# Maxima of the first three heads computed beside the last two context batches, in an eight-core layer-block kernel

### Which function is being tuned?

```python
x = x + jnp.tanh(g_xattn[0]) * _L0_xattn_ref(_layernorm(x, axis=-1), ctx_1024, ctx_1024, ...,
                                             mask_BxS2_bf0, fside_SxS2_0, Wq, bq, Wk, bk, Wv, bv, Wo, bo)
...
# _L0_xattn_ref: B, T, E = 8, 256, 128; S = 1601; H = 16; D = 8
q = (query @ Wq.T + bq).reshape(B, T, H, D).transpose(0, 2, 1, 3)
k = (key @ Wk.T + bk).reshape(B, S, H, D).transpose(0, 2, 1, 3)
v = (value @ Wv.T + bv).reshape(B, S, H, D).transpose(0, 2, 1, 3)
scores = jnp.einsum('bhtd,bhsd->bhts', q, k) * scale
scores = scores + attn_mask[None, None, :, :]
scores = jnp.where(pad, -jnp.inf, scores)
probs = jax.nn.softmax(scores, axis=-1)
out = jnp.einsum('bhts,bhsd->bhtd', probs, v)
return out.transpose(0, 2, 1, 3).reshape(B, T, E) @ Wo.T + bo
```

### What was edited?

Three heads' pieces (24) are computed inside the preparation, twelve in each of the last two batches (`nb` 6 and 7): one after each of the four key matmuls, two after each of the four value steps. They use banks `psT[1]` and `psT[2]`, and the values of these batches the two banks `psO` and `psT[0]` instead of four. In `attend0` the loop begins at head 0, with pieces three heads ahead instead of four (`AHEAD0` 2). The attention mask is loaded behind the context tiles of batches 6 and 7, and the untransposed context before them; its statistics move from batch 6 to batch 5. A key load of 17 rows becomes one of 16 and one of 1. The second key group is loaded in the preparation as well. The clamp of the fill values, and the tanh of the gates, move into `attend0`. A smaller buffer (`pad16`) now lies over `q32`. `row_max0`, `negative_max0` and `give_max0` are the former `row_max`, `negative_max` and `give_max`, moved out of `attend0`.

```diff
+EARLY0 = 3
+GROUP_LOADS = 16 * 18
...
-        for row, count in ((0, AGAIN), (AGAIN, D0)):
+        for row, source, count in ((0, 0, PAD_ROW), (PAD_ROW, PAD_ROW, 1), (AGAIN, 0, D0)):
             sp.dma_start(w.keys[p0 + row:p0 + row + count, k0:k0 + 4, c0:c0 + n],
-                         w.kd[b, 0:count, h0:h0 + 4, PIECE_AT[j]:PIECE_AT[j] + n]).then_inc(w.group_loaded[g % KEPT0], 16)
+                         w.kd[b, source:source + count, h0:h0 + 4, PIECE_AT[j]:PIECE_AT[j] + n]).then_inc(w.group_loaded[g % KEPT0], 16)
...
+def piece_bank(m, p):
+
+    return m.psT[1 + p % 2] if p < 8 * EARLY0 else m.psT[p % 3]
+
+
+def forward0(nc, pe, m, w, n, i):
+
+    buf, hh, p = n // 4 % KEPT0, n % 4, 8 * n + i
+    if i == 0 and n % 4 == 0:
+        pe.wait_ge(w.group_loaded[buf], GROUP_LOADS * (n // 4 // KEPT0 + 1))
+    depth = 2 if p < 8 * EARLY0 else 3
+    if p >= depth:
+        pe.wait_ge(w.a_read, p - depth + 1)
+    t, j = i // 4, i % 4
+    r, o = slice(64 * (j % 2), 64 * (j % 2) + 64), j // 2 * BANK
+    half = w.queries[r, buf, hh, :].rearrange("p (s t) -> p s t", t=TT)[:, :, t]
+    nc.tensor.matmul(piece_bank(m, p)[:, 0:PIECE[j]], half, w.keys[r, 4 * buf + hh, o:o + PIECE[j]],
+                     start=True, stop=True).then_inc(w.a_full, 1)
...
+    TWO_BANKS = 6
+
+    def early_pieces(nb, q, beside_keys):
+        first = 12 * (nb - TWO_BANKS) + (q if beside_keys else 4 + 2 * q)
+        return range(first, first + (1 if beside_keys else 2)) if nb >= TWO_BANKS else ()
...
+        def value_bank(nb, q):
+            return w.banks[q] if nb < TWO_BANKS else [m.psO, m.psT[0]][q % 2]
...
+                sp.dma_start(ctx[:, :, :], dram["ctx"]).then_inc(ctx_loaded, 16)
+                load(6)
+                load(7)
                 for t in range(TT):
                     sp.dma_start(w.attn_mask[:, t, :], dram["attn_mask"][:, t, :]).then_inc(attn_loaded, 16)
-                load(6)
-                load(7)
-                sp.dma_start(ctx[:, :, :], dram["ctx"]).then_inc(ctx_loaded, 16)
                 sp.wait_ge(rows_stored, 16 * 4)
                 sp.wait_ge(const_loaded, 16 * 5)
                 sp.wait_ge(keys_stored[0], 32)
                 load_queries0(sp, w, 0)
                 load_keys0(sp, w, 0)
-                sp.dma_start(w.filling[:, :, :], dram["mask_fill"]).then_inc(x_loaded[0], 16)
+                sp.dma_start(w.filling[:, :, :], dram["mask_fill"]).then_inc(w.filling_loaded, 16)
                 sp.dma_start(m.packs["later_pack"][:, :], dram["later_pack"]).then_inc(first_loaded, 16)
+                load_queries0(sp, w, 1)
+                load_keys0(sp, w, 1)
+                for n in range(EARLY0):
+                    give_max0(sp, w, n)
...
+                        early_forwards(early_pieces(nb, q, True))
+
+                def early_forwards(pieces):
+                    for p in pieces:
+                        if p == 0:
+                            pe.wait_ge(v_taken, 4 * TWO_BANKS)
+                        forward0(nc, pe, m, w, p // 8, p % 8)
+
+
+                def values(nb, q):
+                    if nb >= TWO_BANKS:
...
+                        pe.wait_ge(v_taken, 4 * nb + q - (nb > TWO_BANKS or q > 0))
...
                     keys(nb)
-                    values(nb)
+                    for q in range(4):
+                        values(nb, q)
+                        early_forwards(early_pieces(nb, q, False))
...
-                act.wait_ge(first_loaded, 16 * 2)
-                nc.scalar.activation(m.gates[:, :], m.gates[:, :], ACT.Tanh).then_inc(s.tanh, 1)
-                act.wait_ge(s.tanh, 1)
...
+                        early_maxima(early_pieces(nb, q, True))
+
+                def early_maxima(pieces):
+                    for p in pieces:
+                        if p == 0:
+                            dve.wait_ge(attn_clamped, 1)
+                        row_max0(nc, dve, m, w, p // 8, p % 8)
+                        if p % 8 == 1 and p > 8:
+                            negative_max0(nc, dve, w, p // 8 - 1)
...
                     keys(nb)
+                    for q in range(4):
+                        early_maxima(early_pieces(nb, q, False))
+                    if nb == 5:
+                        context_moments()
+                        context_statistics()
                     if nb in (1, 2):
...
-                pool.wait_ge(x_loaded[0], 32)
-                nc.gpsimd.tensor_scalar(w.filling[:, :, :], w.filling[:, :, :], FAR, -FAR, ALU.min, ALU.max
-                                        ).then_inc(attn_clamped, 1)
-                pool.wait_ge(attn_clamped, 2)
+                pool.wait_ge(attn_clamped, 1)
...
-        AHEAD0 = 3
-        ITERATIONS = range(-AHEAD0 - 1, HEADS + 2)
+        AHEAD0 = 2
+        ITERATIONS = range(HEADS + 2)
...
+                    if EARLY0 <= it + AHEAD0 < HEADS:
+                        give_max0(sp, w, it + AHEAD0)
...
+                act.wait_ge(w.pack_loaded, 16 * 2)
+                nc.scalar.activation(m.gates[:, :], m.gates[:, :], ACT.Tanh).then_inc(s.tanh, 1)
                 fill_first(0)
...
+                pool.wait_ge(w.filling_loaded, 32)
+                nc.gpsimd.tensor_scalar(w.filling[:, :, :], w.filling[:, :, :], FAR, -FAR, ALU.min, ALU.max
+                                        ).then_inc(w.attn_clamped, 1)
+                pool.wait_ge(s.tanh, 1)
```

More of the change, by code:

```diff
@@ L191, in block_attention0 @@
         w.ctx_rows_stored = s.sem("c1_rows_stored")
+        w.junk, w.top = sb("a0_junk", [P, 3, PIECE[0]], F16), sb("a0_top", [P, 2, TT, 4])
+        w.lowest = sb("a0_lowest", [P, 4, TT], F16)
+        w.a_full, w.a_read, w.max_done = (s.sem(f"a0_{n}") for n in ("a_full", "a_read", "max_done"))
+        w.max_stored = [s.sem(f"a0_max_stored{i}") for i in range(2)]
         w.group_loaded = [s.sem(f"a0_group_loaded{i}") for i in range(KEPT0)]
@@ L222, in load_queries0, with row_max0, negative_max0, give_max0 @@
                          w.qd[source:source + count, h0:h0 + 4, b * T:(b + 1) * T]).then_inc(w.group_loaded[g % KEPT0], 16)
+def piece_bank(m, p):
[12 more added lines that the diff above has]
+                     start=True, stop=True).then_inc(w.a_full, 1)
+def row_max0(nc, dve, m, w, n, i):
+    t, j, p = i // 4, i % 4, 8 * n + i
+    dve.wait_ge(w.a_full, p + 1)
+    nc.vector.tensor_tensor_reduce(w.junk[:, p % 3, 0:PIECE[j]], piece_bank(m, p)[:, 0:PIECE[j]],
+                                   w.attn_mask[:, t, PIECE_AT[j]:PIECE_AT[j] + PIECE[j]], 1.0, LOWEST, ALU.add, ALU.max,
+                                   w.top[:, n % 2, t, j:j + 1]).then_inc(w.a_read, 1)
+def negative_max0(nc, dve, w, n):
+    dve.wait_ge(w.a_read, 8 * n + 8)
+    if n >= 4:
+        dve.wait_ge(w.max_stored[n % 2], 32 * (n // 2 - 1))
+    nc.vector.tensor_reduce(w.lowest[:, n % 4, :], w.top[:, n % 2, :, :], AX.X, ALU.max, negate=True).then_inc(w.max_done, 1)
+def give_max0(sp, w, n):
+    buf, hh = n // 4 % KEPT0, n % 4
+    sp.wait_ge(w.max_done, n + 1)
+    if n >= 2:
+        sp.wait_ge(w.max_stored[n % 2], 32 * (n // 2))
+    for p0 in (0, 64):
+        r = p0 + MAX_ROW
+        sp.dma_start(w.queries[r:r + 1, buf, hh, :].rearrange("o (p t) -> o p t", t=TT),
+                     w.lowest[:, n % 4:n % 4 + 1, :]).then_inc(w.max_stored[n % 2], 16)
 def prepare0(nc, m, s, dram, w):
@@ L238, in prepare0 @@
     mask_loaded = s.sem("p0_mask_loaded")
+    w.filling_loaded, w.attn_clamped, w.pack_loaded = x_loaded[0], attn_clamped, first_loaded
     mask_step, cleared, q_done = (s.sem(f"p0_{n}") for n in ("mask_step", "cleared", "q_done"))
     ZEROED = 2
+    TWO_BANKS = 6
+    def early_pieces(nb, q, beside_keys):
+        first = 12 * (nb - TWO_BANKS) + (q if beside_keys else 4 + 2 * q)
+        return range(first, first + (1 if beside_keys else 2)) if nb >= TWO_BANKS else ()
     per_round = HALVES0 // MASK_ROUNDS
@@ L253, in prepare0 @@
         qst = sb("p0_qst", [P, 2, TOK], F16)
-        pad8, pad16 = sb("p0_pad8", [B, KW], U8), sb("p0_pad16", [B, KW], F16)
+        pad8, pad16 = sb("p0_pad8", [B, KW], U8), q32[0:B, :, :].rearrange("p a c -> p (a c)").bitcast(F16)[:, 0:KW]
         columns, rows32 = sb("c1_columns", [P, 2, SC]), sb("c1_rows32", [2 * SC, P])
@@ L325, in keys @@
                                          start=True, stop=True).then_inc(k_full, 1)
[L328 to L338, removed]
+                        early_forwards(early_pieces(nb, q, True))
[7 more added lines that the diff above has]
+                        pe.wait_ge(v_taken, 4 * nb + q - (nb > TWO_BANKS or q > 0))
+                    elif nb == 1:
+                        pe.wait_ge(q_taken, q + 1)
+                    elif nb > 1:
+                        pe.wait_ge(v_taken, 4 * (nb - 1) + q + 1)
+                    for i, c in enumerate(chunks_of(q)):
+                        o, r = PIECE_AT[q] + i * P, rows(c)
+                        ins = nc.tensor.matmul(value_bank(nb, q)[0:r, i * P:(i + 1) * P], ctxT[nb % 3][:, o:o + r],
```

(64 more changed lines are left out.)

### What does the profiler show before the change?

How to read it: one execution, slowest core, us unless ns; L and a number is a source line. 1 busy time by engine, 2 the same in 40 slices (tenths; PEclk the granted TensorE clock), 3 DMA queues, 4 the chain that set the end, 5 groups by cost and what they waited for, 6 DMA issues and landing times. The chain is left out here.

```text
span 1106.5 us, 28672 instructions; the slowest of 8 cores (1100.4 to 1106.5 us)
## 1 busy us (share of the span) xinstructions
PE 977.1 (88%) x10912; PEld 466.6 (42%) x10912; DVE 896.5 (81%) x3123; ACT 761.9 (69%) x1079; POOL 221.4 (20%) x194
## 2 busy tenths in 40 slices
PE   5875999999999999999999999987363688999967
PEld 3651333333333333333333333336142355556646
DVE  6735899999999999999999999926897677775316
ACT  3541799999999999999999999973250154445432
POOL 2112011211000000000000000001342187788830
PEclk9875799999999999999999999997566689999979
DMA  8872111212111111111111111002600302212010
GB/s 237 239 266 92 23 41 39 53 39 47 25 23 28 23 26 24 25 27 22 27 24 25 26 22 28 9 1 68 243 1 0 74 21 56 66 26 51 2 53 6
DMA packets 79495, 58.80 MB, mean 53 GB/s; under 512 B 43588, under 2 KB 70934, under 8 KB 78973
## 3 DMA queue, kind: packets, MB, share of 16 engines
q1 hardware_dynamic: 76765, 49.09, 17.7%
q10 hardware_dynamic: 2592, 7.87, 1.8%
HBM read 40.74 MB, written 8.57 MB: 45 GB/s over the span
## 5 line engine op out<-in xcount | busy, mean ns | idle before, releaser
L737 ACT ACTIVATE a_probs<-psS 128x1024 f32<-128x1024 f32 (+2 forms) x512 | 427.9, 861 | 44.6 <-PE psS L653 41.5
L784 DVE CUSTOM_DVE_ANT_0 a_junk<-psT,a_mask 128x384 f16<-128x384 f32 (+1 forms) x683 | 372.4, 572 | 9.0 <-PE psT L625 8.8
L668 PE MATMUL psX<-a_probs,a_values 128*9 128x256 f32 x3072 | 238.1, 382 | 1.1 <-ACT a_probs L737 1.1
L653 PE MATMUL psS<-a_queries,a_keys 64*128 64x256 f16 x1664 | 215.8, 275 | 1.6 <-ACT psS L745 0.8
L625 PE MATMUL psT<-a_keys,a_queries 64*128 64x384 f16 (+1 forms) x683 | 206.3, 345 | 0.8 <-DVE a_top L784 0.4
L784 DVE CUSTOM_DVE_ANT_0 a_junk<-psX,a_mask 128x384 f16<-128x384 f32 (+1 forms) x341 | 194.6, 571 | 5.3 <-PE psX L625 5.2
L638 PE MATMUL psS<-a_mask_t,a_stack 128*64 128x512 f16 (+1 forms) x1024 | 147.0, 367 | 0.3
L745 ACT COPY psS<-a_filling 128x1024 f32<-128x1024 f32 x128 | 130.2, 1017 | 5.6 <-PE psS L690 1.5
L625 PE MATMUL psX<-a_keys,a_queries 64*128 64x384 f16 (+1 forms) x341 | 117.5, 344 | 1.3 <-DMA a_keys<-a_kd 1.1
L799 DVE COPY psS<-a_filling 128x512 f32<-128x512 f32 x128 | 88.9, 695 | 20.2 <-ACT a_probs L737 15.9
L625 PEld LDWEIGHTS psT<-a_keys,a_queries 64*128 64x128 f16 x683 | 59.8, 94 | 98.0 <-issue 51.8
(11 more groups left out here) (395 smaller groups left out, 1355.8 us busy)
## 6 DMA issues: line engine op xcount, KB each, us to landing
p_ctxT<-in_ctx_t SPq DMA_DIRECT2D x6, 832.0 KB, 10.8
a_keys<-a_kd SPq DMA_DIRECT2D x96, 51.0 KB
a_both<-a_made_first SPq DMA_DIRECT2D x32, 132.0 KB, 2.4
a_kd<-p_kst ACTq DMA_DIRECT2D x10, 416.0 KB, 7.7
a_queries<-a_lowest SPq DMA_DIRECT2D x256, 0.5 KB, 2.2
a_both<-a_made_last SPq DMA_DIRECT2D x32, 100.1 KB, 2.3
a_kd<-p_raw ACTq DMA_DIRECT2D x6, 416.0 KB, 11.2
a_keys<-a_kd SPq DMA_DIRECT2D x96, 24.0 KB
```

Source lines behind the costliest of these rows:

```text
L653: ins = nc.tensor.matmul(m.psS[:, o:o + T], keys[r, 4 * buf + hh, key_cols(cs[x])], queries[r, buf, hh, :], start=False, stop=True, skip_g ...
L668: ins = nc.tensor.matmul(psO[o:o + VW, :], w.values[:, b, PROB_ORDER[at], h, :], probs[:, n % 2, at, :], start=(sl == 2), stop=False, skip ...
L737: nc.scalar.activation(dst, slot_chunks0(sl), ACT.Exp).then_inc(exp_done, 1)
L784: nc.vector.tensor_tensor_reduce(junk[:, (8 * n + i) % 3, 0:PIECE[j]], psA[(8 * n + i) % 3][:, 0:PIECE[j]], mask[:, t, PIECE_AT[j]:PIECE_A ...
```

### How fast was the old version?

| | |
|---|---|
| time, median of 3 | 1108.66 us (1108.44 to 1110.67) |
| the profiled execution | 1108.26 us, span 1106.5 us on the slowest core |
| spans of the cores | 1100.4 to 1106.5 us |
| busy over the span | TensorE 88%, VectorE 81%, ScalarE 69%, GpSimd 20% |
| busy from 150 to 700 us | TensorE 550.00 of 550 us, VectorE 536.00, ScalarE 515.91 |
| clock granted to TensorE, 150 to 700 us | 1.00 |
| forward matmul (line 625) into psT, mean | 345 ns |
| preparation | from 0 to 95.1 us |

### What did the forecast say?

It took the preparation to stand on transfers and TensorE to be busy without a gap from 150 to 700 us. Terms: -15 + 2.8 - 1 = -13 us, giving 1096 us, range 1086 to 1107.

### Faster or slower?

The kernel needs nearly the same time, 0.3% less.

The changed kernel is faster by 0.3%: ratio to the kernel before 0.997, 95% interval 0.9959 to 0.9981; medians 1106.13 us against 1108.74 us over nine runs each. By the ratio that is 3.3 us where 12.7 us were forecast, and outside the range. Ratios compare fast runs alone: one run of the kernel before and two of the changed one, longer at a lower clock, are left out. The profiled execution took 1103.45 us, its slowest core a span of 1101.7 us.

A forecast was written before the change was run, and what follows sets the result against it.

The forecast's parts named there:

- The key group and the mask would be there near 72 us: In the preparation: if 16-row loads spare SyncE its long hold, what the first early piece needs arrives near 72 us.
- The first piece would merely start there: In batches six and seven: 24 pieces run between the key and value matmuls, the first once mask and key group arrive.
- Two batches and 24 pieces take about 24 us at half clock: End of preparation: about 12 us of keys and values plus 24 x 0.5 = 12 us of pieces, ending near 97 us.
- Head 0 follows at once, its exponent 3.5 us later: Start of first attention: first exponent about 3.5 us after the preparation, near 100.5 us against 115.52, 15 us saved.
- One more head in the loop costs up to 2.8 us: Attention loop: the shorter lead puts one head's eight forward matmuls back, at most 8 x 0.345 = 2.8 us.
- an earlier clock gives 1: Attention warm-up: TensorE's clock rises earlier, at most 2 us more, none for sure; the sum books -1 us.
- The rival: Preparation: key group lands only near 90 us, first exponent at 117.5, time 1113 us; chance of slower 0.07.
- the 15 us forecast at the first exponent: Warm-up of the first attention: first exponent near 100.5 us against 115.52, so 15 us saved.

### Why was the prediction wrong?

The direction was right, the size was not: 3.3 us gained where 12.7 were forecast. The main cause of what was measured: **the key loads cut from 17 rows into 16 and 1 give more than the whole change does, and the maxima in the preparation, queued on TensorE ahead of batches that were ready, take back most of what this cut and the shorter lead give.** With the cut alone the kernel gained 0.65% (ratio 0.9935), with the shorter lead alone 0.39% (0.9961); with everything but the cut it lost 0.31% (1.0031). With all of the change kept and only the 24 pieces (the matmuls and row maxima of three heads) put back behind the preparation it gained 1.6% (0.984), and the first exponent came at 100.7 us instead of 110.2. That the direction was right is in part luck: the forecast booked the gain on the early pieces, which cost time.

Point by point:

1. *The key group and the mask would be there near 72 us.* This step failed and holds most of the miss. The key group came at 80.5 us, a mean over the cores. I took the end of SyncE's hold for the arrival: the hold did end at 72.65 us, but its data was in use only at 79.93 us, with the transfer engines 92% busy from 65 to 80 us. With 768 KB taken out ahead of it the first piece started at 78.6 us, so these bytes account for 1.9 us; what the mask and the contexts ahead of it account for was not tried, and the rest of the delay stays open. The mask was nearly as late: GpSimd had it clamped at 77.68 us on the profiled core and at 78.8 us as a mean. So an earlier key group alone would not have brought the first maximum to 72 us.
2. *The first piece would merely start there.* The mechanism was left out: the first piece stands in TensorE's queue ahead of three of the four key matmuls and all values of batch 6, and of batch 7. So about 13 us of work stood still for 14.2 us. It could have run: without early pieces, the same two batches ran from 65.84 to 79.5 us without a gap, beside the transfers, and the first exponent came at 100.7 us, not 110.2. I had charged these batches as 12 us behind the arrival, and had not seen that as a cost of the change: the kernel before does them while the key group and the last loads of the preparation travel, and TensorE still idles 11.05 us behind them. The Trainium skill, "TensorE: Matmul & The Clock Gate", section "Part 2: What happens when you issue a matmul", says that only weight loads are pulled ahead and that matmuls stay in program order; the trace agrees, with 14.21 us before the first piece and none of the ready matmuls in them.
3. *Two batches and 24 pieces take about 24 us at half clock.* The number was met, 24.9 us (79.93 to 104.8), by luck: two errors cancelled. The 5.54 us that were read as the key matmuls of both batches are those of one batch, at a granted clock of 0.51, so both at half clock would have cost 11 us and not 5.5. But the clock was not half: it was 0.67 from 80 to 92 us and 1.00 from 92 to 104. The 24.9 us are no less than the sum of 13.7 us for the two batches by themselves (at a clock of 0.81) and 24 x 0.48 = 11.5 us for the pieces by themselves (at 0.50), so the interleaving saved nothing that can be seen. With all pieces beside batch 7, 14.2 us of waiting became 6.65 us, but the rest took 22.7 us, as value steps and pieces waited for one another in TensorE's queue and the clock stayed near half.
4. *Head 0 follows at once, its exponent 3.5 us later.* The 3.4 us were right; the passage from the preparation's block to the attention's, 2.0 us (104.8 to 106.8, with the last row copy in it, issued at 105.43 us), was left out.
5. *One more head in the loop costs up to 2.8 us, an earlier clock gives 1.* Oversized: with the shorter lead alone, the loop took 634.0 us against 634.2 us with the long lead on the same chip, and the kernel gained 4.4 us. In the changed kernel the loop took 623.0 us against 623.4: the two terms together were -0.4 us, where +1.8 were forecast.
6. *The rival: a late arrival, at 90 us, makes it slower.* This was the right mechanism, at about half of its size: the key group came 8.5 us after the forecast 72, not 18. Without the cut the arrival was at 87.3 us and the kernel was slower than before by 3.5 us, with the first exponent at 118.3 us. The 16-row loads were named as the condition, but their worth was booked on the pieces: that they let SyncE issue the last loads of the preparation (the fill values and the last constants) at 73 us instead of 82, and open the next phase at 87.5 instead of 93.8 us, with nothing else changed, was not asked.

The sum for the first exponent, on the profiled core: forecast 100.5, measured 110.2; 7.9 us are the arrival, 2.0 us the passage, and 24.9 for 25 us and 3.4 for 3.5 us take back 0.2. Of the 15 us forecast at the first exponent 1.4 were never there, as the profiled core stood at 115.52 us and the mean of the cores at 114.1. For the time, the gain of 3.9 us at the first exponent (114.1 to 110.2 as means) is close to the 3.3 us of the ratio.

Why the 17-row load is slow is argued, not shown. With it, the transfer engines were 55% busy at 193 GB/s from 65 to 80 us and 20% busy at 47 GB/s from 76 to 84 us, while TensorE waited for the key group (the cut left out, the rest of the change kept); with 16 rows and 1 they were 92% busy at 283 GB/s from 65 to 80 us. The Trainium skill, "DMA: Bandwidth & Descriptors", section "Why a DMA increments its semaphore by 16 and not by 1", says that a transfer is spread over the largest number of engines, up to 16, that divides its outer dimension on both sides: by that rule 17 rows go to one, 16 rows to sixteen. The shares agree in direction: 20% is about three of the 16 engines, with loads of 8 rows in the same group; no trace here shows the single engines.

Not settled: what the new order of the mask and the context is worth by itself. It was in every kernel that kept the rest of the change, and was not run alone. With the pieces behind the preparation the phase opened at 85.1 us, with the cut of the key loads alone at 87.5 us on another chip, so at the opening the order and the moved loads together are worth about 2.4 us. Nor was it tried to load the second key group later in that kernel, though SyncE's issue of it ends right before the opening.

### What carries over to other kernels?

When a change has several parts, ask of each one what it gives with the others left out; here two small parts carried the gain and the large one cost. Work that waits for a transfer belongs in the queue behind all work that is ready: before moving it forward, look for when its data lands, not for when the issue is done. Check the outer size of each load on the path: with eight key loads, four of them of 17 rows, the issuer was held 24.5 us, and with the 17 rows cut into 16 and 1 and nothing else changed 15.0 us (means over the cores).

### What did the runs show of the hardware?

An issuing engine's hold and the data's arrival are two things: the last key load of the group was issued by 72.65 us and its matmul started at 79.93 us. And key loads of 17 rows beside the same rows as 16 and 1, of the same bytes: over all cores and kernels here that load the same bytes ahead of them, SyncE was held 22.1 to 25.4 us by the first and 13.6 to 16.2 us by the second. A matmul that waits for a transfer holds up matmuls queued behind it: 14.21 us passed in front of the first piece, while the same batches ran without a gap when the pieces stood behind them.
